# Layered kernel: the first layer's first tile begun between the turnings, with filler products in the convolution

### What does this kernel compute?

```python
x_pad = jnp.pad(x, ((0, 0), (K - 1, 0), (0, 0)))
conv = conv_b + sum((x_pad[:, k:k + L, :] * conv_w[k, 0] for k in range(K)))
proj = conv @ Wp + bp
B_t = jax.nn.softplus(proj[..., :N])
C_t = jnp.tanh(proj[..., N:])
u = x @ Ws + bs
# state = decay * state + dt * b_t * u_t ; y_t = c_t * state   (a scan over the positions)
return y @ Wo + bo          # x = x + this
```

### What does the change do?

The steps `turn`, `bias` and `dec` become steps of the three lists, with two turnings to a step. On TensorE the bias product and tile 0's projection `bc0` come after `turn2`, that is after six of the sixteen turnings. ScalarE does `b0 c0 e0 l0` between its copies of turnings. VectorE adds the bias after three of its copies, and makes `dec` after all eight. The bias product uses bank 3 of PSUM in place of bank 6. Each of the convolution's parts 8 to 14 is followed by the same sixteen products once more, into bank 7, which nobody reads (filler products).

```diff
-        PE_STEPS = "bc0 u0 bc1 u1 bc2 out0 u2 bc3 1.0 out1 2.0 u3 3.0 out2 bc4 u4 bc5 1.1 2.1 out3 3.1 u5 bc6 out4 u6 bc7 u7 out5 out6 out7"
-        ACT_STEPS = "b0 c0 e0 l0 b1 e1 c1 b2 l1 0.0 e2 l2 1.0 c2 2.0 b3 3.0 e3 0.1 c3 b4 c4 l3 e4 1.1 l4 b5 2.1 3.1 e5 l5 b6 e6 c5 l6 c6 b7 c7 e7 l7 0.2"
-        DVE_STEPS = "scan0 out0 0.0 scan1 out1 scan2 3.0 4.0 0.1 out2 5.0 scan3 out3 6.0 scan4 3.1 4.1 out4 scan5 5.1 scan6 out5 scan7 out6 6.1 0.2"
+        PE_STEPS = "turn0 turn1 turn2 bias0 bc0 turn3 turn4 turn5 turn6 turn7 u0 bc1 u1 bc2 out0 u2 bc3 1.0 out1 2.0 u3 3.0 out2 bc4 u4 bc5 1.1 2.1 out3 3.1 u5 bc6 out4 u6 bc7 u7 out5 out6 out7"
+        ACT_STEPS = "turn0 turn1 turn2 b0 turn3 c0 turn4 e0 turn5 l0 turn6 turn7 b1 e1 c1 b2 l1 0.0 e2 l2 1.0 c2 2.0 b3 3.0 e3 0.1 c3 b4 c4 l3 e4 1.1 l4 b5 2.1 3.1 e5 l5 b6 e6 c5 l6 c6 b7 c7 e7 l7 0.2"
+        DVE_STEPS = "turn0 turn1 turn2 bias0 turn3 turn4 turn5 turn6 turn7 dec0 scan0 out0 0.0 scan1 out1 scan2 3.0 4.0 0.1 out2 5.0 scan3 out3 6.0 scan4 3.1 4.1 out4 scan5 5.1 scan6 out5 scan7 out6 6.1 0.2"
...
             def l0_b(t):
                 p = t % 2
+                if t == 0:
+                    act.wait_ge(bias_ready, 1)
...
-            dve.tensor_scalar(dec[:, :], carry[:, 0:FT], sc[:, 10:11], None, ALU.mult).then_inc(s_par, 1)
-            dve.wait_ge(bias_product, 1)
-            dve.tensor_tensor(out=sc[:, 2:4], in0=PS[:, 6, 0:2], in1=cols[:, 0:2], op=ALU.add).then_inc(bias_ready, 1)
+
+            def bias_dve(_):
+                dve.wait_ge(bias_product, 1)
+                dve.tensor_tensor(out=sc[:, 2:4], in0=PS[:, 3, 0:2], in1=cols[:, 0:2], op=ALU.add).then_inc(bias_ready, 1)
+
+            def dec_dve(_):
+                dve.tensor_scalar(dec[:, :], carry[:, 0:FT], sc[:, 10:11], None, ALU.mult).then_inc(s_par, 1)
+                dve.wait_ge(s_par, 5)
...
                 last.then_inc(conv_product, 1)
+                if 8 <= j < 15:
+
+                    for c in range(8):
+                        for h in range(DH):
+                            q = slice(h * L, (h + 1) * L)
+                            pe.matmul(PS[q, 7, c * B:(c + 1) * B], Tz[q, 8 * j + c, :], Xs[q, 8 * j + c, :],
+                                      start=True, stop=True)
...
-            for j in range(16):
-                turn_pe(j)
-            pe.wait_ge(s_l0w, 16)
-            pe.wait_ge(turned_kept_a, 8)
...
+            def turn_tile(t):
+                turn_pe(2 * t)
+                turn_pe(2 * t + 1)
+
+            def bias_pe(_):
+                pe.wait_ge(s_l0w, 16)
...
             def l0_bc(t):
+                pe.wait_ge(turned_kept_a, t + 1)
+                pe.wait_ge(turned_kept_d, t + 1)
                 wait(pe, c_ready, t - 1)
...
             def l0_out(t):
                 p = t % 2
+                if t == 0:
+                    pe.wait_ge(turned_kept_a, NT)
+                    pe.wait_ge(turned_kept_d, NT)
```

More of the change, by code:

```diff
@@ L813, in _ @@
                 conv_evac(j)
-            for j in range(0, 16, 2):
-                turn_evac(j)
-            act.wait_ge(conv_turned, 16)
             def l0_b(t):
                 p = t % 2
+                if t == 0:
+                    act.wait_ge(bias_ready, 1)
                 wait(act, proj_done, 2 * t + 1)
@@ L941, in step_state @@
                     act.activation(hid[:, m, :], uz[:, m, :], ACT.Tanh).then_inc(state_ready, 1)
-            act.wait_ge(bias_ready, 1)
-            l0_walk(ACT_STEPS, front_act, b=l0_b, c=l0_c, e=l0_e, l=l0_l)
+            l0_walk(ACT_STEPS, front_act, turn=lambda t: turn_evac(2 * t), b=l0_b, c=l0_c, e=l0_e, l=l0_l)
             act.wait_ge(l0_product, 4 + 2 * NT)
@@ L1015, in _ @@
                 conv_evac(j)
-            for j in range(1, 16, 2):
-                turn_evac(j)
-            dve.tensor_scalar(dec[:, :], carry[:, 0:FT], sc[:, 10:11], None, ALU.mult).then_inc(s_par, 1)
-            dve.wait_ge(bias_product, 1)
-            dve.tensor_tensor(out=sc[:, 2:4], in0=PS[:, 6, 0:2], in1=cols[:, 0:2], op=ALU.add).then_inc(bias_ready, 1)
+            def bias_dve(_):
[4 more added lines that the diff above has]
+                dve.wait_ge(s_par, 5)
             def l0_scan(t):
@@ L1048, in l0_out @@
                                              op1=ALU.add).then_inc(x_after_l0, 1)
-            dve.wait_ge(s_par, 5)
             def front_dve(r, F):
@@ L1298, in leak @@
                                   op=ALU.mult).then_inc(state_leaked, 1)
-            l0_walk(DVE_STEPS, front_dve, scan=l0_scan, out=l0_out)
+            l0_walk(DVE_STEPS, front_dve, turn=lambda t: turn_evac(2 * t + 1), bias=bias_dve, dec=dec_dve, scan=l0_scan, out=l0_out)
             dve.tensor_copy(identr[:, :], ident).then_inc(router_split, 1)
@@ L1395, in _ @@
             pe.wait_ge(conv_kept_d, 8)
-            for j in range(16):
-                turn_pe(j)
-            pe.wait_ge(s_l0w, 16)
-            pe.wait_ge(turned_kept_a, 8)
[L1400 to L1406, removed]
+            def turn_tile(t):
[3 more added lines that the diff above has]
+                pe.wait_ge(s_l0w, 16)
+                for q in range(2):
+                    for th_ in range(2):
+                        for k in range(DH):
+                            last = pe.matmul(PS[:, 3, q:q + 1], wq[:, k, q, (1 - th_) * N:(1 - th_) * N + P],
+                                             cols[:, 5 + k:6 + k], start=th_ == 0 and k == 0,
+                                             stop=th_ == 1 and k == DH - 1)
+                last.then_inc(bias_product, 1)
             def l0_proj(t, qs):
@@ L1653, in keep_busy @@
                     pe.matmul(PS[:, BH, :], wzh[:, 0, 0:P], rw1h[:, 0, 0:2 * FT], start=True, stop=True)
-            pe.wait_ge(turned_kept_d, 8)
             def front_first(r, F):
@@ L1660, in front_first @@
                 front_pe(r, F)
-            l0_walk(PE_STEPS, front_first, bc=l0_bc, u=l0_u, out=l0_out)
+            l0_walk(PE_STEPS, front_first, turn=turn_tile, bias=bias_pe, bc=l0_bc, u=l0_u, out=l0_out)
             pe.wait_ge(router_split, 3)
```

### What does the profiler show before the change?

How to read it: one execution, slowest core, us unless ns; L and a number is a source line. 1 busy time by engine, 2 the same in 40 slices (tenths; PEclk the granted TensorE clock), 3 DMA queues, 4 the chain that set the end, 5 groups by cost and what they waited for, 6 DMA issues and landing times. The chain is left out here.

```text
span 870.8 us, 15024 instructions
## 1 busy us (share of the span) xinstructions
PE 761.6 (87%) x5216; PEld 667.3 (77%) x5216; DVE 596.2 (68%) x1093; ACT 414.2 (48%) x835; POOL 374.2 (43%) x397
## 2 busy tenths in 40 slices
PE   6858667899999999999996986986998999899896
PEld 6836346778887878888884865986998898899665
DVE  2467965988888788878889552543875776586374
ACT  2377715456565645555551413332554455355143
POOL 2593332533332333433338073775542442452462
PEclk9998859999999999989997997997999999999999
DMA  9960069000000000000010225894434442542211
GB/s 365 410 251 2 1 236 343 1 1 25 1 25 1 25 0 25 1 25 1 1 38 0 73 84 166 251 294 149 138 100 147 127 140 95 155 122 91 77 58 43
DMA packets 64249, 89.06 MB, mean 102 GB/s; under 512 B 5552, under 2 KB 53552, under 8 KB 64176
## 3 DMA queue, kind: packets, MB, share of 16 engines
q1 hardware_dynamic: 57744, 71.13, 23.7%
q0 software_dynamic: 6144, 16.79, 6.0%
q10 hardware_dynamic: 288, 0.17, 0.1%
HBM read 47.18 MB, written 40.89 MB: 101 GB/s over the span
## 5 line engine op out<-in xcount | busy, mean ns | idle before, releaser
L1350 PE MATMUL PS<-xh,w13h 128*128 128x512 f32 x256 | 105.2, 411 | 6.8 <-DVE xl L1114 5.4
L1351 PE MATMUL PS<-xl,w13h 128*128 128x512 f32 x256 | 103.6, 405 | 0.0
L1352 PE MATMUL PS<-xh,w13l 128*128 128x512 f32 x256 | 102.9, 402 | 0.0
L694 POOL TENSOR_TENSOR cnd<-cnd,gates 128x512 f32<-128x512 f32 x16 | 22.8, 1425 | 176.4 <-ACT cnd L857 176.4
L744 POOL DMA_INDIRECT sorted_x<-ring,slot_of x64 | 63.2, 988 | 55.3 <-DVE slot_of L1195 24.7
L876 ACT ACTIVATE hh<-hbuf 128x512 fp32r<-128x512 f32 x64 | 40.2, 629 | 91.9 <-DVE hbuf L1123 86.3
L1107 DVE TENSOR_TENSOR hlo<-hbuf,hh 128x512 fp32r<-128x512 f32 x64 | 53.9, 842 | 37.5 <-ACT hh L876 37.5
L777 POOL TENSOR_TENSOR o<-z,hid 128x128 f32<-128x128 f32 x64 | 32.0, 500 | 107.1 <-ACT hid L941 107.0
L1226 DVE TENSOR_TENSOR bl<-PS,bh 128x512 fp32r<-128x512 f32 (+1 forms) x48 | 32.1, 668 | 66.4 <-ACT bh L906 66.4
L759 POOL DMA_INDIRECT picked<-sorted_y,slot_by_step x64 | 62.9, 982 | 28.7 <-issue 27.1
L1644 PEld LDWEIGHTS PS<-hid,whT 128*128 128x128 f32 x512 | 62.1, 191 | 16.5 <-ACT hid L941 16.5
(11 more groups left out here) (216 smaller groups left out, 2329.3 us busy)
## 6 DMA issues: line engine op xcount, KB each, us to landing
sorted_x<-zero SPq DMA_DIRECT2D x4, 2944.0 KB, 19.5
rows_in<-sorted_x SPq DMA_DIRECT2D x44, 256.0 KB, 3.5
sorted_y<-by SPq DMA_DIRECT2D x44, 256.0 KB, 2.5
w_raw<-in_wst_dram SPq DMA_DIRECT2D x10, 512.0 KB, 12.9
Xs<-in_xs_dram SPq DMA_DIRECT2D x8, 512.0 KB, 9.8
Tz<-in_tz_dram SPq DMA_DIRECT2D x8, 512.0 KB, 10.8
xT<-in_xt_dram SPq DMA_DIRECT2D x8, 512.0 KB, 12.1
x_rows<-rowbuf SPq DMA_DIRECT2D x16, 256.0 KB, 2.4
```

The lines of the kernel that those rows point to most:

```text
L1350: pe.matmul(o, wh, bh, start=first, stop=False, **kw)
L1351: pe.matmul(o, wh, bl, start=False, stop=False, **kw)
L1352: return pe.matmul(o, wl, bh, start=False, stop=last, **kw)
```

### What were the times without the change?

| | |
|---|---|
| median of 3 runs | 873.21 us (871.63 to 874.55) |
| the profiled execution's own time | 872.64 us |
| its span in the profile | 870.8 us |
| mean granted TensorE clock | 0.945 |
| busy share PE / DVE / ACT / POOL | 87% / 68% / 48% / 43% |

### What did the forecast say?

Between 20 and about 65 us a dependency chain, no full engine, was taken to bound the kernel; +2.4 fillers, -6.0 order, +1 to +2 copies, -1 to -3 clock and collisions gave about -4 us: 869.4 us, range 865.0 to 874.0.

### Did it help?

Change in run time: +0.73%.

| | before | after |
|---|---|---|
| median of 7 runs each, taken together | 873.21 us (870.36 to 874.98) | 878.99 us (877.46 to 881.46) |
| ratio, 95% interval | | 1.0073 (1.0052 to 1.0094) |
| profiled execution / its span | 872.64 / 870.8 us | 881.2 / 879.5 us |
| convolution's last copy by VectorE starts | 29.55 us | 39.68 us |
| first turning starts | 30.39 us | 40.52 us |

The kernel became 5.8 us slower. The table says where: the convolution ends 10.1 us later, and the rest of the first layer gives more than half of that back.

What follows compares the result with a forecast made beforehand.

Steps and rivals of the forecast that it cites:

- the idle time absorbs the fillers: Convolution's end, 20 to 28 us: seven filler parts cost 5.7 us, TensorE's idle time takes 3.3, convolution ends 2.4 us later.
- the sum: Whole kernel: +2.4 fillers, -6.0 order, +1 to +2 copies in between, -1 to -3 clock and fewer collisions: about -4 us.
- The order's gain of 6.0 us: First tile's start: bias product and first projection no longer wait for ten of sixteen turnings, 6.0 us.
- copies in between: First tile: late turnings' copies between ScalarE's steps, and VectorE's copies before the scan, lose +1 to +2 us.
- a start just behind a subtraction: First tile's scan: starting just after 47.48 us, it is held to the same end and the tile gains nothing.
- Clock and fewer collisions: First output product about 0.8 us shorter, next tile's scan ahead of further subtractions: -1 to -3 us.
- The slower outcome that I named: First layer: fillers' 2.4 us stay on the path, subtractions hold the scan as before; about 875.5 us.
- the chain carries the change to the end: After the first tile: later tiles hang on its dependency chain, which carries about -4 us to the kernel's end.

### Why was the prediction wrong?

**The main cause.** I forecast 869.4 us, a gain; the kernel took 878.99 us. The slowdown is that of the filler products: put alone into the kernel before, they gave a ratio of 1.0058 (1.0037 to 1.0079), and with the new order alone the kernel took 1.0001 (0.9973 to 1.0028) of its time. They cost so much because TensorE's instructions run short. Around the convolution's end they arrive in blocks of 16 KB, 256 instructions, one per 5.9 to 6.2 us while bulk loads fill the DMA engines, and TensorE uses up a block in 4.0 us. With the later loads held back, so that the DMA engines were empty, one such block could be used after 4.0 us, and a wait of 2.25 us at that instruction shrank to 0.19 us. The fillers are 448 instructions, 1.75 blocks, and 1.75 x 5.9 = 10.3 us; the convolution ended 10.1 us later. That these agree so well is in part luck: the last wait for a block ended 5.85 us later (33.74 against 27.89 us), and the rest is work behind it, 95 more product records at 29 ns, 2.8 us, and about 1.5 us in which the clock was at its lower level. With fillers of 512 columns, the same TensorE time in 56 instructions, the convolution ended only 2.05 us later.

**The step that failed: "the idle time absorbs the fillers".** I put seven parts at 5.7 us and took off 3.3 us of idle time between 20 and 28 us, which left +2.4 us. The idle time was read as room. Those rows of TensorE gave "issue" as what it waited for, no data and no engine, and the waits stood inside a part, where the program has none. The kernel before showed the spacing too, 127 records and 5.9 us from each wait for issue to the next:

```profile
16.09 3.74 PE L1368 MATMUL PS<-Xs,Tz 64*64 64x64 f32 x111 [0.68 <-issue]
20.20 0.68 PE L1368 MATMUL PS<-Xs,Tz 64*64 64x64 f32 x16 [0.37 <-DMA Tz<-in_tz_dram]
21.96 3.89 PE L1368 MATMUL PS<-Xs,Tz 64*64 64x64 f32 x127 [1.08 <-issue]
27.89 1.62 PE L1368 MATMUL PS<-Xs,Tz 64*64 64x64 f32 x49 [2.04 <-issue]
```

They were waits for instructions, and work that is itself made of as many instructions cannot fill them: the idle time grew from 3.5 to 5.9 us (all waits between 17 and 34 us). The rest of the 10.1 us is the fillers' own 7 x 0.93 = 6.5 us, and about 1.5 us in which the clock was at its lower level after the wait that ended at 33.74 us, less 0.3 us by which this execution was ahead before the first filler. The fillers' own time was also put too low, 5.7 us for 6.5 us: the row of 1.62 us was read as two parts, but its 49 records are one and a half. Work that takes few instructions did find the room: the fillers of 512 columns cost 2.05 us, near the 2.4 us of the sum.

**The order's gain of 6.0 us, less 1 to 2 for copies in between: not there in the time.** The new order was to bring the first tile forward by ten of sixteen turnings. The moved steps did begin earlier: with the order alone the bias product started at 36.06 us, before at 40.13 us. But the tile's end did not move: the scan started at 47.78 us, 0.10 us behind one of GpSimd's subtractions, and the first output product at 54.45 us against 54.02 us. I had named exactly this case, a start just behind a subtraction, and then counted the gain in the sum all the same. It was a case with two outcomes, and no average of them was a likely time. Where the start fell ahead of a subtraction, with the new order and fillers of 512 columns, the product began at 52.53 us. What was left of the gain at the layer's last addition to x was 1.3 us with the order alone and 2.8 us with those fillers, in single executions; the time of neither kernel differs measurably from that of the kernel before.

**Clock and fewer collisions, -1 to -3 us: right in kind, of no effect on the time that could be measured.** The first output product took 1.14 us at a granted clock of 1.00 in place of 1.90 us at 0.56, as forecast. The order did this: with the order alone the product took 1.24 us, with the fillers alone 2.08 us.

**The slower outcome that I named, 875.5 us.** Sign and place were right, the fillers on the path and the scan held; its size rested on the same 2.4 us.

**That the chain carries the change to the end: in part.** The delay was 10.1 us at the first turning, 8.4 at the first output product, 4.5 at the layer's last addition (125.60 against 121.11 us). GpSimd's weight splitting ended only 4.4 us later (69.30 against 64.92 us), so the later tiles met less of it: the last operation of the second tile's scan took 0.49 us in place of 2.38 us. TensorE also kept its higher clock where it had lost it before, which may have added to this and was not tested apart; the changed kernel's busy time by stretch shows 1.00 from 84 to 96 us, where the kernel before, some 5 us ahead in its work, had 0.58 and 0.85:

```profile
84.00:90.00 6.00, 3.65 (x30) 2.98 (x27) 5.86 (x9) 5.30 (x8) 3.18 (x5) 1.00 0.00 0
90.00:96.00 6.00, 4.82 (x40) 3.61 (x41) 4.70 (x6) 4.68 (x9) 1.00 (x1) 1.00 0.00 0
```

From the layer's last addition to the end the single profiled executions of the seven kernels took between 749.7 and 757.3 us without a pattern, so where the rest of the measured 5.8 us arises stays open.

### What carries over to other kernels?

An idle time is room only once its cause is known: "issue" in the middle of a run of small products that wait for nothing, at equal counts of instructions, is a wait for the program itself, and more instructions lengthen it. While bulk loads fill the DMA engines, count instructions as well as work: here products of 512 columns streamed what eight times as many of 64 do, in as much time (1.03 against 1.10 us for a filler part) and an eighth of the supply. And where a gain depends on starting ahead of another engine's long operation, forecast the two cases, not their mean.

### What did the runs show of the hardware that was not expected?

- Blocks of 256 instructions came 5.9 to 6.2 us apart behind bulk loads of 400 GB/s. With the later loads held back and the DMA engines empty, one block could be used 4.0 us after the one before (31.42 after 27.42 us). From the packet's passing to TensorE's going on it took 2.2 to 2.5 us behind bulk loads (25.00 to 25.25 us, restart at 27.54 us; 31.25 to 31.50 us, restart at 33.74 us) and 2.7 to 2.9 us without them (28.50 to 28.75 us, restart at 31.42 us), so what the loads lengthen is the time until the packet passes.
- A small product took about 29 ns per record at 64 columns (a part of 32 records every 0.93 us), and a part of 8-column products took no less (1.05 against 1.10 us).
- After the same instructions and the same idle time of 2.04 us the granted clock stayed at 1.00 in one execution (the kernel before) and stood at 0.50 from 29 to 34 us in another (the order alone). What decides it, these runs do not show.
